# Layer 1 of a fused two-layer transformer on Trainium2: the four row gathers of a batch issued one at a time, each behind a progress wait on TensorE

### Which function is being tuned?

```python
x = x + tanh(g_xattn[0]) * L0_xattn(layernorm(x), ctx, mask0)     # x: (16, 256, 256), ctx: (16, 77, 256), 16 heads
x = x + tanh(g_ffn[0])   * L0_ffn(layernorm(x))                   # 8 experts, each token goes to its top 2
x = x + tanh(g_xattn[1]) * L1_xattn(layernorm(x), ctx, ctx, mask1)
x = x + tanh(g_ffn[1])   * L1_ffn(layernorm(x))                   # Fourier layer, folded to one 256x256 product
...
def L0_ffn(x):                                                    # x: (4096, 256)
    topw, sel = top_k(softmax(x @ gate_w.T), 2)
    topw = topw / sum(topw)
    ...
    gate, up = split(x @ gate_up_w[e].T)                          # per expert e
    expert_out = (up * gelu(gate)) @ down_w[e].T
    out = sum over the two chosen experts of topw * expert_out
```

### What was edited?

In the steps of layer 1 that gather (steps 0 to 12), the four gathers of batch b+3 no longer stand together at the end of GpSimd's step. The first stands ahead of `kdiag` and waits for the values product of the batch before; the second stands behind `kdiag` and waits for the second score group; the third waits for the fourth score group and stands ahead of `ln_root` of batch b-1; the fourth stands behind both `ln_root` calls and waits for the copy that TensorE's Fourier product reads. `recall` runs a step earlier, for batch b+4 ahead of `normalise`; `slots` gets one more entry, set to zero, for the recall behind the last batch. The gathers of batches 0 to 2, ahead of the steps, stay as they were.

```diff
-            def gather(b):
-
-                wait_apart(pool, s.places_recalled, b.i + 1)
-                for t in range(QT):
-                    for k in range(2):
-                        pool.indirect_dma_start(
-                            out=yg[:, b.par, t, k], out_offset=None, in_=ys_d,
-                            in_offset=bass.IndirectOffsetOnAxis(
-                                ap=slot[:, b.par, 2 * t + k:2 * t + k + 1],
-                                axis=0)).then_inc(s_gat[b.par], 16)
+            def gather(b, n):
+
+                t, k = n // 2, n % 2
+                pool.indirect_dma_start(
+                    out=yg[:, b.par, t, k], out_offset=None, in_=ys_d,
+                    in_offset=bass.IndirectOffsetOnAxis(
+                        ap=slot[:, b.par, n:n + 1], axis=0)).then_inc(s_gat[b.par], 16)
+
+            def gather_whole(b):
+                wait_apart(pool, s.places_recalled, b.i + 1)
+                for n in range(2 * QT):
+                    gather(b, n)
 
             def step(b, front, tail, pre, ld):
                 pv = b.after(-1)
+                part = ld and b.layer == 1
+                if part:
+                    wait_apart(pool, s.places_recalled, b.i + 4)
+                    wait_apart(pool, s.weighted_values, GS * b.n)
+                    gather(b.after(3), 0)
                 if front:
                     kdiag(b.after(1), 0)
                     kdiag(b.after(1), 1)
+                if part:
+                    wait_apart(pool, s.scores, GS * b.n + 2)
+                    gather(b.after(3), 1)
+                    wait_apart(pool, s.scores, GS * b.n + 4)
+                    gather(b.after(3), 2)
...
                     ln_root(1, s.root_after, s.variance_after, pv)
                 if pre:
                     root(b.after(2))
-                if ld and b.layer == 1:
-                    gather(b.after(3))
+                if part:
+                    if tail:
+                        wait_apart(pool, s.normed_after_high, pv.n + 1)
+                    gather(b.after(3), 3)
...
             def step(b, front, tail, pre, ld):
                 nx, pv = b.after(1), b.after(-1)
-                if ld and b.layer == 1:
-                    recall(b.after(3))
...
                     else:
                         finish(pv)
+                if ld and b.layer == 1:
+                    recall(b.after(4))
                 normalise(b)
```

More of the change, by code:

```diff
@@ L237, in build @@
         slot = sb("slot", [P, 2, QT * 2], I32)
-        slots = sb("slots", [P, NB, QT * 2], I32)
+        slots = sb("slots", [P, NB + 1, QT * 2], I32)
         gap = sb("gap", [P, NB, QT], F32)
@@ L696, in _ @@
             wait_apart(pool, s.expert_rows_stored, (tend + 1) * 16)
-            gather(at(1, 0))
+            gather_whole(at(1, 0))
             kdiag(at(1, 0), 0)
             root(at(1, 0))
-            gather(at(1, 1))
+            gather_whole(at(1, 1))
             kdiag(at(1, 0), 1)
-            gather(at(1, 2))
+            gather_whole(at(1, 2))
             root(at(1, 1))
@@ L1173, in _ @@
             dve.wait_ge(s.consts_in, 16)
+            dve.memset(slots[:, NB], 0)
             dve.memset(brows[:], 0.0)
@@ L1233, in _ @@
             ch.link(dve.tensor_scalar(shift[:], ntf[:], float(S), -float(CAP), ALU.mult, ALU.add))
-            ch.link(dve.tensor_copy(slotx[:], slots[:].rearrange("p b k -> p (b k)")))
+            ch.link(dve.tensor_copy(slotx[:], slots[:, 0:NB].rearrange("p b k -> p (b k)")))
             n = NB * QT * 2
@@ L1243, in _ @@
             ch.link(dve.tensor_tensor(slotz[:], slotx[:], slott[:], ALU.add))
-            ch.link(dve.tensor_copy(slots[:].rearrange("p b k -> p (b k)"), slotz[:]))
+            ch.link(dve.tensor_copy(slots[:, 0:NB].rearrange("p b k -> p (b k)"), slotz[:]))
             ch.link(dve.memset(wone[:], 0.0))
@@ L1334, in _ @@
             combine(at(1, 2))
+            recall(at(1, 3))
             steps(dve, 1, step)
```

### What did one profiled run look like?

One profiled execution on the slowest core, in us unless ns is written; L12 is line 12 of the kernel. 1 busy time (PEld: TensorE's weight loads), 2 busy tenths in 40 slices (PEclk: granted clock), 3 DMA queues, 4 the chain that ended last, 5 costly groups with the idle time before them and its releaser, 6 DMA issues. The chain is left out here.

```text
span 1317.1 us, 34807 instructions
## 1 busy us (share of the span) xinstructions
PE 1192.3 (91%) x11942; PEld 1006.3 (76%) x11942; DVE 893.9 (68%) x2615; ACT 577.1 (44%) x1232; POOL 297.3 (23%) x482
## 2 busy tenths in 40 slices
PE   1699999997679999999999999999994999999996
PEld 1388888886468888888888888888872788888884
DVE  3488888887346575665755757575554778888773
ACT  2366666675132242422424232332221666666663
POOL 2235454543300000000000000000004444455510
PEclk9799999999779999999999999999995999999998
DMA  6634334445433031131210313100112222222210
GB/s 217 222 126 140 125 125 136 138 133 179 162 102 96 32 102 54 56 100 32 97 64 32 128 32 128 33 26 31 33 45 71 82 80 78 78 81 88 88 31 25
DMA packets 82208, 119.40 MB, mean 91 GB/s; under 512 B 27522, under 2 KB 49799, under 8 KB 80086
## 3 DMA queue, kind: packets, MB, share of 16 engines
q1 hardware_dynamic: 64598, 61.85, 15.1%
q0 software_dynamic: 11776, 46.15, 10.9%
q10 hardware_dynamic: 5760, 10.49, 2.1%
HBM read 64.54 MB, written 47.19 MB: 85 GB/s over the span
## 5 line engine op out<-in xcount | busy, mean ns | idle before, releaser
L1620 PE MATMUL bank<-tiles,we 128*128 128x256 f16 x3456 | 415.1, 274 | 9.9 <-issue 9.1
L1620 PEld LDWEIGHTS bank<-tiles,we 128*128 128x128 f16 x3456 | 336.1, 98 | 59.6 <-issue 19.8
L899 ACT ACTIVATE tiles<-bank 128x256 f32<-128x256 f32 x288 | 110.3, 383 | 362.0 <-PE bank L1620 350.4
L1284 DVE SCALAR_TENSOR_TENSOR tiles<-bank,tiles 128x256 f32<-128x256 f32 x288 | 121.8, 423 | 182.2 <-ACT tiles L899 181.1
L1633 PE MATMUL bank<-we,tiles 128*128 128x256 f16 x1728 | 231.2, 273 | 6.1 <-DVE tiles L1288 5.1
L1633 PEld LDWEIGHTS bank<-we,tiles 128*128 128x128 f16 x1728 | 162.5, 98 | 39.2 <-DVE tiles L1288 16.6
L1422 PE MATMUL bank<-qT,kbd 128*128 128x256 f16 x960 | 149.1, 274 | 5.5 <-issue 2.2
L1028 DVE TENSOR_REDUCE bm<-bank 128x4 bf16<-128x308 f32 x256 | 117.1, 473 | 34.8 <-PE bank L1400 27.2
L1290 DVE TENSOR_TENSOR tiles<-tiles 128x256 f16<-128x256 f32 x288 | 122.6, 426 | 9.8
L431 DVE TENSOR_TENSOR pr<-pr 128x512 f16<-128x512 f32 x160 | 108.3, 681 | 19.0 <-ACT pr L768 16.3
L1422 PEld LDWEIGHTS bank<-qT,kbd 128*128 128x128 f16 x960 | 92.1, 98 | 23.9 <-issue 4.0
(11 more groups left out here) (184 smaller groups left out, 1830.3 us busy)
## 6 DMA issues: line engine op xcount, KB each, us to landing
expert_out<-zeros SPq DMA_DIRECT2D x16, 896.0 KB
tiles<-expert_in SPq DMA_DIRECT2D x37, 256.0 KB, 2.6
wes<-in_guT POOLq DMA_DIRECT2D x9, 1024.0 KB, 5.5
expert_out<-tiles ACTq DMA_DIRECT2D x36, 256.0 KB, 2.0
pr<-in_guT POOLq DMA_DIRECT2D x7, 1024.0 KB, 5.1
yg<-in_dnT POOLq DMA_DIRECT2D x7, 1024.0 KB, 7.0
xin<-in_x SPq DMA_DIRECT2D x16, 256.0 KB
xb<-in_x SPq DMA_DIRECT2D x16, 256.0 KB, 3.0
```

The costliest lines, as they stand in the source:

```text
L899: act.activation(ge[:, fc % 2], bank[1 + fc % 3][:, 0:S], ACT.Gelu, scale=INV).then_inc(s.gelu, 1)
L1284: dve.scalar_tensor_tensor(a32[:, fc % 2], bank[1 + fc % 3][:, S:2 * S], INV, ge[:, fc % 2], ALU.mult, ALU.mult).then_inc(s.product, 1)
L1620: last = pe.matmul(bank[1 + fc % 3][:, half * S:(half + 1) * S], gate_up[:, par, c, i, col:col + P], xT[:, j, c], start=n == 0, stop=n == 5)
```

### What were the times without the change?

| | |
|---|---|
| time, median of 3 executions | 1321.8 us (1320.85 to 1322.78) |
| the profiled execution's own time | 1318.87 us |
| its span | 1317.1 us |
| TensorE (PE) busy | 1192.3 us, 91% |
| VectorE (DVE) busy | 893.9 us, 68% |
| ScalarE (ACT) busy | 577.1 us, 44% |
| GpSimd (POOL) busy | 297.3 us, 23% |

### Did it help?

New time over old: 1.0092, so slower.

| | before | after |
|---|---|---|
| median of 8 executions each, same sessions | 1320.44 us (1318.2 to 1322.78) | 1332.44 us (1331.11 to 1334.27) |
| ratio to before, 95% interval | | 1.0092 (1.0080 to 1.0104) |
| span of the profiled execution | 1317.1 us | 1334.0 us |
| PE busy | 1192.3 us | 1198.4 us |
| POOL busy | 297.3 us | 297.6 us |

The account below looks back on a forecast made before the run. The prediction took TensorE to bound the kernel in layer 1's steady stretch. It added 12 steps times 1.4 us, 17 us, to 1321.8 us, stating about 1338 us, range 1328 to 1346.

Parts of the forecast that it names:

- TensorE bounds the steady part of layer 1: Steady layer 1: TensorE busy 139.87 of 140 us, so moving gathers wins almost nothing and any TensorE wait is paid in full.
- The chain score group, gather, root, VectorE's statistics, first maximum, TensorE's third maxima product: Layer 1 steps: first maximum ends about 1171.46, product starts 1171.47, no slack; the gather starts the root 1.9 us later.
- The other three gathers: First, second and fourth gathers: fall into GpSimd's idle time and should cost nothing that TensorE sees.
- The other side: VectorE's later operations have unseen slack, maxima run quicker away from four gathers: about 1318 us; faster by over 0.2%, chance 0.08.
- 1.4 us a step, in 12 steps, 17 us: Steps 1 to 12: root delays VectorE 1.0 to 1.9 us, likeliest 1.4; TensorE loses that each step, 17 us in all.
- a quicker root: Root behind the attention, on GpSimd: may run quicker as its input is long there; VectorE delay 1.0 to 1.9 us.

### Why was the prediction right, and which term was too large?

The main cause: the third of the four gathers stands on GpSimd ahead of the inverse square root that the layernorm behind the attention needs, and VectorE, behind its wait for that root, is what TensorE's maxima products wait for. With this gather moved to right behind the root, and everything else of the change kept, the kernel took 1319.66 us, 0.9996 (0.9986 to 1.0006) of the kernel before; with it ahead of the root 1332.44 us, 1.0092 (1.0080 to 1.0104). The kernel before, with one of its gathers moved ahead of the root and nothing else of the change, took 1336.18 us.

- **TensorE bounds the steady part of layer 1, so a stall is paid in full and there is nothing to win from spreading.** Right. It was busy 139.87 of 140 us before and 130.57 us after. With the third gather behind the root, and so all the spreading but no delay, it was 139.86 us, and the time was that of the kernel before. VectorE's waits for landed gathers, 4.8 us in ten steps, did vanish, but they were off the path: VectorE waited elsewhere in the step instead, for ScalarE's softmax weights, 7.9 us with the third gather behind the root and 7.3 us in the changed kernel, against 0.7 us before.
- **The chain score group, gather, root, VectorE's statistics, first maximum, TensorE's third maxima product has no slack.** Right in eight of the twelve steps. That product started without idle time before and waits 1.14 to 1.18 us for the maximum in steps 5 to 12 after. In steps 1 to 4 it waits 0.26 us or not at all, and those steps grew less, as said below. Two power operations of 1.40 or 1.95 us in all put ahead of the root in the kernel before, with no gather moved, gave 1332.97 us; two gathers ahead of the root gave a stall of 2.40 to 2.44 us in steps 5 to 12 and 1349.26 us.
- **The other three gathers cost nothing.** Right, by the same run with only the third gather moved back.
- **The other side, that VectorE has hidden slack and the maxima run quicker without gathers beside them.** It didn't happen: the median of a maximum between 1100 and 1240 us was 477 ns before and 477 ns after, and a part of the delay was taken up only in the first four steps.
- **1.4 us a step, in 12 steps, 17 us.** This term was too large; 12.0 us were measured. (Added to 1321.8 us it gives about 1339 us, not the 1338 us stated.) The prediction reckoned that every step loses the same. In a step from the fifth on the root ends 3.16 us behind the fourth score group and not 1.89 us, so 1.27 us is the delay, and these eight steps grew by 1.24 to 1.29 us. But the first four steps grew by only 1.03, 0.44, 0.49 and 0.82 us. Steps 1 and 2 are unrolled: their waits have constants and no one-element operations behind them. In step 2 the root came 0.75 us later and not 1.27, and TensorE idled 0.26 us at the third maxima product. In steps 3 and 4 TensorE stood already at the first maxima product, before the change 0.68 and 0.32 us and after it 1.09 and 1.14 us, in step 3 by the profile for the small key transfers, and while it stands there VectorE catches up; the growth of these stalls, 0.41 and 0.82 us, is about all that the steps grew. In step 1 it stands there too after the change, 0.89 us, and didn't before. In step 4 one of the eight key transfers took 1.30 us to issue before the change and 1.86 us after it, against 0.6 us for the others, and in step 3 one took 1.92 and 1.54 us, so the same transfers are a likely reason in step 4; that isn't shown. What held TensorE there in step 1, and why the stalls at that place grew, isn't settled.

The loop's 1.27 us are also less than the time by which the root starts later. GpSimd lost about 2.2 us to the wait's operation and the gather, but the root with the operation of its wait, 2.15 us before, took 1.25 us, as it no longer ran beside VectorE's low halves of the softmax weights. The timeline of the kernel before:

```profile
1166.97 1.46 DVE L431 TENSOR_TENSOR pr<-pr 128x512 f16<-128x512 f32 x2
...
1167.74 0.74 POOL L591 TENSOR_SCALAR ve<-mv 128x2 f32<-128x2 f32 x1
...
1170.78 0.19 POOL L591 TENSOR_SCALAR ve<-mv 128x2 f32<-128x2 f32 x1
```

The same operation took 0.74 us while VectorE worked on its two operands in SBUF, and 0.19 us, for the root of another batch, when it didn't. The prediction had allowed for a quicker root and put the delay between 1.0 and 1.9 us, which holds the 1.27 us. Its reason was another, that the root's input would lie ready for long; it didn't reckon with VectorE's operation beside the root.

### What carries over to other kernels?

An engine that is 23% busy can still hold the chain that feeds the busiest one: before work is put "into the idle time" of such an engine, look for the next operation behind that place that somebody waits for, and put the work behind it and not ahead. Here two neighbours swapped decide between 1319.66 and 1332.44 us. A wait that stood in the trace already (VectorE 0.6 to 0.9 us for `rstd`, every step) pointed at that operation. And count a per-step cost step by step: here the first four steps, two unrolled and two that already stalled elsewhere, lost 0.44 to 1.03 us each and the steady ones 1.24 to 1.29 us.

### What did the runs show of the hardware?

VectorE's operation on two SBUF inputs holds up GpSimd's small ones until it ends. In the kernel before, two such operations of VectorE ran from 1166.97 to 1167.63 and from 1167.74 to 1168.43. GpSimd's one-element operation beside the first ran to 1167.67, and its scale operation beside the second to 1168.48; they took 0.54 and 0.74 us, and 0.18 and 0.19 us elsewhere. The Trainium skill, page "SBUF — State Buffer", sections "🔬 SBUF: two separate sides" and "Who interferes with whom", says that VectorE and GpSimd share a pair of ports as an exclusive lock, held for a whole instruction, also where VectorE reads two SBUF inputs against a GpSimd operation that reads SBUF. The trace agrees with that: GpSimd's ends lie 0.05 us behind VectorE's.

The same meeting made the turns between steps in two of the runs. The filler of two power operations took 1.40 us in one step and 1.95 us in the next; in the second its first operation started in the same moment as VectorE's (1153.81) and took 1.28 us, against 0.72 us. With one gather moved alone, the two one-element operations ahead of it took 0.35 us in one step and 1.01 us in the next, where the second of them started just behind VectorE's second one (1154.32) and not ahead of it.

Gathers are longer too where they start beside such a VectorE operation. In the kernel before:

```profile
1174.58 0.68 DVE L431 TENSOR_TENSOR pr<-pr 128x512 f16<-128x512 f32 x1
1174.72 1.35 POOL L633 DMA_INDIRECT yg<-expert_out,slot  x1 [0.30 <-issue]
```

In the changed kernel the gather ahead of the root took 1.45 us (1176.73 to 1178.18), and the median of all 64 gathers is 0.99 us. All 24 gathers of 1.33 us or more, in the traces of both kernels, started while such an operation had 0.48 to 0.61 us left; the 38 beside which it began only with them or later took 0.94 to 1.06 us. So a gather that comes second waits, and one that comes first doesn't. The same lock is a possible reason; no run here separates it.
